# A three-layer graph network: 52 edge blocks of 62 columns in place of 50 of 64 and a tail of 23, with a new order of the preparation's gathers

## What was changed

A block is now 62 columns, and `COLS` is rounded up to 3224, which is 52 blocks with no tail. The selected columns of a block stay 12 and 18, so the gathered ones fall to 50 and 44. The edge stage still works in 16 groups of 4 columns, in buffers 64 columns wide, whose last two columns are set to zero once; only the first 62 columns of a result are evacuated. The code of the tail is gone from every engine; the last three blocks, in which the last partition has few edges or none, load the edge attributes in parts. Two zeroing transfers have other piece sizes (8 columns in place of 11, and 13 pieces in place of 11).

In the preparation POOL gathers 40 of the 50 columns of block 0, then the 99 pieces of `dst`, then the last 10 columns (`LATE0`) of block 0, then scatters the node rows, and only then gathers block 1.

```diff
@@ -28,21 +28,21 @@
     HID = w1.shape[1]
-    COLS = -(-E // P)
+    CB = 62
+    COLS = -(-E // (P * CB)) * CB
     EP = P * COLS
...
     NREAL = N - (P - 1) * NCOL
-    CB = 64
     NB = COLS // CB
-    TAIL = COLS - NB * CB
     ROUNDS = NB // 2
-    assert NB == 2 * ROUNDS and 0 < TAIL and REAL > (NB - 1) * CB and REAL < NB * CB
+    WB = REAL // CB
+    assert NB == 2 * ROUNDS and REAL > 0 and 4 < WB < NB
     assert 0 < NREAL < NCOL and EP + NP < 1 << 24
     GW = 4
-    GB = CB // GW
-    GT = -(-TAIL // GW)
+    GB = -(-CB // GW)
+    WIDE = GB * GW
     HW = 18
@@ -55,6 +55,7 @@
     PG0 = CB - KG0
+    LATE0 = 10
     VG = 4
@@ -80,9 +81,10 @@
     AHEAD = 4
-    ZW = 586
+    ZW = 496
+    ZR = 8
     assert EARLY == 2 and NV % 3 == 0 and all(c0 % 4 == 0 for c0, _ in QUARTERS)
-    assert COLS % 11 == 0 and 2 * COLS == 11 * ZW
+    assert COLS % ZR == 0 and 2 * COLS == 13 * ZW and ZR * D <= ZW
     LOADS = 7 + 3 * 6
...
@@ -498,7 +500,7 @@
 
-                n = CB if b < NB else TAIL
+                n = CB
                 for rows in (slice(0, 112), slice(112, P - 1)):
@@ -521,10 +523,10 @@
             def whole_columns(table):
-                return bass.AP(tensor=table.tensor, offset=0, ap=[[COLS * D, P], [D, (NB - 1) * CB], [1, D]])
+                return bass.AP(tensor=table.tensor, offset=0, ap=[[COLS * D, P], [D, WB * CB], [1, D]])
 
             def load_whole(k, j0):
-                from_edges(lambda table: sp.dma_start(slot0[k][:, :, 2 * D:3 * D], whole_columns(table)[:, bass.ds(j0, CB), :])
+                from_edges(lambda table: sp.dma_start(slot0[k][:, 0:CB, 2 * D:3 * D], whole_columns(table)[:, bass.ds(j0, CB), :])
                            .then_inc(s_ed[k], 16))
...
@@ -593,23 +595,23 @@
                     compared(1 - k, r * 2 + (k + 1))
-            for b in range(NB - 4, NB + 1):
+            for b in range(WB // 2 * 2 - 2, NB):
                 k = b % 2
-                if b + 3 <= NB:
-                    filled(1 - k, b + 1, (b + 1) * CB, CB if b + 3 < NB else TAIL)
-                if b + 1 <= NB:
-                    passed_max(1 - k, b - 1, (b - 1) * CB, CB if b + 1 < NB else TAIL)
+                if b + 3 < NB:
+                    filled(1 - k, b + 1, (b + 1) * CB, CB)
+                if b + 1 < NB:
+                    passed_max(1 - k, b - 1, (b - 1) * CB, CB)
                 else:
                     store_max(1 - k, (b - 1) * CB, CB, b)
-                if b + 2 <= NB:
+                if b + 2 < NB:
                     sp.wait_ge(s_t, (b + 1) * GB)
-                    if b + 2 < NB - 1:
+                    if b + 2 < WB:
                         load_whole(k, (b + 2) * CB)
...
                     compared(1 - k, b + 1)
-            store_max(NB % 2, NB * CB, TAIL, NB + 1)
+            store_max(1 - NB % 2, (NB - 1) * CB, CB, NB)
 
...
@@ -681,8 +683,7 @@
                 for k in range(2):
-                    one_round(k, (NB - 2 + k) * CB, ROUNDS * 16 * PG, done + NB - 1 + k, TAIL if k == 0 else 0)
-                store_sum(NB % 2, NB * CB, TAIL, done + NB + 1)
+                    one_round(k, (NB - 2 + k) * CB, ROUNDS * 16 * PG, done + NB - 1 + k, 0)
             sp.wait_ge(s_fin, len(QUARTERS))
@@ -788,25 +789,29 @@
             copy_index(1, CB, CB)
-            fetch(0, 0, PG0, 0, None, None, 0)
+            pool.wait_ge(s_index, 1)
+            pool.sem_inc(s_begun, 1)
+            for j in range(PG0 - LATE0):
+                gather_one(slot0[0][:, j, 0:D], x, index[:, 0, j:j + 1], s_xs[0])
             pool.wait_ge(s_rows, 1)
...
                 gather_one(fine[:, c, :], dst_d.rearrange("p (i w) -> (p i) w", w=W), fine_i[:, c:c + 1], s_fine)
-            fetch(1, CB, PG0, 1, 16 * PG0, None, CB)
+            for j in range(PG0 - LATE0, PG0):
+                gather_one(slot0[0][:, j, 0:D], x, index[:, 0, j:j + 1], s_xs[0])
             pool.wait_ge(s_x, 48)
...
             gather_one(x0[:, :], x, dst0_i[:, :], s_x0)
+            fetch(1, CB, PG0, 1, 16 * PG0, None, CB)
             with pool.Fori(1, ROUNDS - 1) as r:
...
             fetch(0, (NB - 2) * CB, PG0, NB - 2, (ROUNDS - 1) * 16 * PG0, (NB - 3) * GB, CB)
-            fetch(1, (NB - 1) * CB, PG0, NB - 1, ROUNDS * 16 * PG0, (NB - 2) * GB, TAIL)
-            fetch(0, NB * CB, TAIL, NB, None, (NB - 1) * GB, 0)
-            pool.wait_ge(s_st0[0], 16 * (ROUNDS + 1))
+            fetch(1, (NB - 1) * CB, PG0, NB - 1, None, (NB - 2) * GB, 0)
+            pool.wait_ge(s_st0[0], 16 * ROUNDS)
             pool.wait_ge(s_st0[1], 16 * ROUNDS)
@@ -827,10 +832,7 @@
                         gather(table_d, k, PG, lambda j: slotg[k][:, j, :], s_g[l][k])
-                pool.wait_ge(s_ind[0], loaded(l, 0, 16 * (ROUNDS + 1)))
                 pool.wait_ge(s_st[0], loaded(l, 0, 16 * ROUNDS))
-                gather(table_d, 0, TAIL, lambda j: slotg[0][:, j, :], s_g[l][0])
-                pool.wait_ge(s_st[0], loaded(l, 0, 16 * (ROUNDS + 1)))
                 pool.wait_ge(s_st[1], loaded(l, 1, 16 * ROUNDS))
@@ -934,13 +936,16 @@
             block0(1, 16 * PG0, 16, GB, 1, CB, 2 * KG0, 2 * KP0)
-            with pe.Fori(1, ROUNDS - 1) as r:
+            with pe.Fori(1, WB // 2) as r:
                 for k in range(2):
...
                            r * (2 * KG0) + (k + 1) * KG0, r * (2 * KP0) + (k + 1) * KP0)
-            block0(0, ROUNDS * 16 * PG0, ROUNDS * 16, (NB - 2) * GB, NB - 2, CB, (NB - 1) * KG0, (NB - 1) * KP0)
-            block0(1, ROUNDS * 16 * PG0, (ROUNDS - 1) * 16 + 48, (NB - 1) * GB, NB - 1, CB)
-            block0(0, ROUNDS * 16 * PG0 + 16 * TAIL, ROUNDS * 16 + 32, NB * GB, NB, TAIL)
+            attrs = [WB // 2 * 16] * 2
+            for b in range(WB // 2 * 2, NB):
+                k = b % 2
+                attrs[k] += 16 if b < WB else 48 if b * CB < REAL else 32
+                block0(k, (b // 2 + 1) * (16 * PG0), attrs[k], b * GB, b, CB,
+                       (b + 1) * KG0 if b + 1 < NB else None, (b + 1) * KP0 if b + 1 < NB else None)
 
@@ -1028,10 +1033,10 @@
             act.wait_ge(s_zs, 1)
-            act.dma_start(xd_v.rearrange("p (a j) f -> p a (j f)", j=11),
-                          zeros[:, 0:11 * D].unsqueeze(1).broadcast_to([P, COLS // 11, 11 * D])).then_inc(s_zero, 16)
+            act.dma_start(xd_v.rearrange("p (a j) f -> p a (j f)", j=ZR),
+                          zeros[:, 0:ZR * D].unsqueeze(1).broadcast_to([P, COLS // ZR, ZR * D])).then_inc(s_zero, 16)
             act.dma_start(ad_v.rearrange("p j h -> p (j h)").rearrange("p (a z) -> p a z", z=ZW),
-                          zeros.unsqueeze(1).broadcast_to([P, 11, ZW])).then_inc(s_zero, 16)
+                          zeros.unsqueeze(1).broadcast_to([P, 13, ZW])).then_inc(s_zero, 16)
 
@@ -1072,7 +1077,7 @@
                         m = (i - 2) // VG - 1 if i < groups + 2 else pieces - 1
-                        j0, j1 = m * VG * GW, min((m + 1) * VG * GW, groups * GW)
+                        j0, j1 = m * VG * GW, min((m + 1) * VG * GW, n)
                         act.wait_ge(s_vp, (0 if base is None else base) + min((m + 1) * VG, groups))
...
@@ -1297,6 +1300,8 @@
 
+            for k in range(2):
+                mark(dve.memset(slot0[k][:, CB:WIDE, :], 0.0))
             mark(dve.memset(coarse_up, 0.0))
@@ -1482,10 +1487,8 @@
             window0(0, NB - 2, ROUNDS * 16, (NB - 1) * KG0, (ROUNDS - 1) * 16)
-            fill(0, TAIL, (ROUNDS + 1) * 16, NB, range(D))
             maxima(0, CB, ROUNDS * 16, NB - 2, (NB - 1) * VG, range(D))
             maxima(1, CB, ROUNDS * 16, NB - 1, NB * VG, range(D))
-            maxima(0, TAIL, (ROUNDS + 1) * 16, NB, NB * VG + 2, range(D))
 
...
@@ -1725,8 +1728,7 @@
                 window(ROUNDS - 1, 0, ahead=False)
-                blockg(1, CB, ROUNDS * 16 * PG, done + NB - 1, first + NB * KP, n1=TAIL, use1=(ROUNDS + 1) * 16)
-                blockg(0, TAIL, ROUNDS * 16 * PG + 16 * TAIL, done + NB)
+                blockg(1, CB, ROUNDS * 16 * PG, done + NB - 1, first + NB * KP)
 
...
                 dve.tensor_copy(mrep[:, :].rearrange("p (h k) -> p h k", h=2),

```

More of the change, by code:

```diff
@@ L144, in gnn_program @@
         adb = over("adb", digit_at, [P, 2, CB, 2], F32)
[L145 to L148, removed]
+        flagb = over("flagb", digit_at + 4 * WIDE * 4, [P, 2, 2, CB], F32)
+        onehot_t = over("onehot_t", digit_at + 8 * WIDE * 4, [P, RT, C2, 2 * P], F32R)
+        keyb = over("keyb", digit_at + 8 * WIDE * 4 + RT * 2 * C2 * P * 4, [P, 2, KG, P], F16)
+        assert 8 * WIDE * 4 + RT * 2 * C2 * P * 4 + 2 * KG * P * 2 <= 2 * COLS * 4
         same0 = over("same0", digit_at, [P, 2, CB], F32)
-        reset0 = over("reset0", digit_at + 2 * CB * 4, [P, 2, CB], F32)
-        keyb0 = over("keyb0", digit_at + 8 * CB * 4 + RT * 2 * C2 * P * 4, [P, 2, KG0, P], F16)
-        picked0 = over("picked0", digit_at + 8 * CB * 4 + RT * 2 * C2 * P * 4 + 2 * KG0 * P * 2, [P, D, C1], F32)
+        reset0 = over("reset0", digit_at + 2 * WIDE * 4, [P, 2, CB], F32)
```

(26 more changed lines are left out.)

## The program it belongs to

```python
# edge stage
e_feat = concat([x[src], x[dst], edge_attr])          # 412500 x 96
v = relu(e_feat @ W1 + b1) @ W2 + b2                  # 96 -> 64 -> 32
x = layernorm(x + maximum(segment_max(v, dst), x))

# three attention layers (2, 2 and 1 heads)
h = x @ W.T
logits = leaky_relu(a_s[src] + a_d[dst])
m = segment_max(logits, dst)
ex = exp(logits - m[dst])
alpha = ex / (segment_sum(ex, dst)[dst] + 1e-16)
out = segment_sum(alpha * h[src], dst) + bias
# tanh scale, ELU and clip between the layers; at the end layernorm(x + out)
```

## The kernel as it stood

| | before |
|---|---|
| median of 3 runs | 13661.65 us (13658.35 to 13662.0) |
| the profiled execution's own time | 13664.41 us |
| its span in the profile | 13662.5 us |
| PE busy | 11654.3 us (85%), 56329 matmuls |
| POOL busy | 10151.9 us (74%), 10563 instructions |
| ACT busy | 8573.3 us (63%) |
| DVE busy | 7350.0 us (54%) |
| of PE: selection matmuls of the layers (L989) | 8381.3 us, x37800 |
| of PE: selection matmuls of the edge stage (L882) | 1915.4 us, x8400 |
| of POOL: gathers of the layers (L756) | 6716.6 us, x6969 |
| of POOL: gathers of the edge stage (L756) | 2517.9 us, x2623 |

### Profiler output for the unedited kernel

One profiled execution on the slowest core, in us unless ns is written; L12 is line 12 of the kernel. 1 busy time (PEld: TensorE's weight loads), 2 busy tenths in 40 slices (PEclk: granted clock), 3 DMA queues, 4 the chain that ended last, 5 costly groups with the idle time before them and its releaser, 6 DMA issues. The chain is left out here.

```text
span 13662.5 us, 180514 instructions
## 1 busy us (share of the span) xinstructions
PE 11654.3 (85%) x56329; PEld 9834.4 (72%) x56329; DVE 7350.0 (54%) x16439; ACT 8573.3 (63%) x15277; POOL 10151.9 (74%) x10563
## 2 busy tenths in 40 slices
PE   2699999999948999999946999999983899999993
PEld 1577777777737888888835888888872788888883
DVE  2344454444435666666644666666652566666664
ACT  0466666666636777777734777777762677777772
POOL 6577777777777777777777777777777777777776
PEclk9899999999968999999977999999996999999996
DMA  6122222222211211222211222112211122222121
GB/s 223 49 66 65 65 65 69 65 65 65 59 29 44 49 46 45 49 49 49 48 37 27 49 48 49 46 45 49 49 45 25 43 49 49 48 49 48 44 49 36
DMA packets 586441, 733.65 MB, mean 54 GB/s; under 512 B 279291, under 2 KB 499419, under 8 KB 553309
## 3 DMA queue, kind: packets, MB, share of 16 engines
q1 hardware_dynamic: 210059, 492.06, 11.8%
q0 software_dynamic: 335584, 184.08, 9.4%
q10 hardware_dynamic: 40688, 56.23, 1.2%
HBM read 428.25 MB, written 303.29 MB: 54 GB/s over the span
## 5 line engine op out<-in xcount | busy, mean ns | idle before, releaser
L989 PE MATMUL psum<-parts,onehot_t 128*128 128x476 f32 x37800 | 8381.3, 384 | 660.8 <-ACT onehot_t L1150 503.6
L989 PEld LDWEIGHTS psum<-parts,onehot_t 128*128 128x128 f32 x37800 | 7224.9, 192 | 1816.7 <-ACT onehot_t L1150 562.9
L756 POOL DMA_INDIRECT ringg<-table_d,index x6969 | 6716.6, 964 | 2123.8 <-issue 2111.0
L1144 ACT ACTIVATE apart<-keyb,iota_key 128x256 bf16<-128x256 f16 x9450 | 3902.0, 494 | 0.0
L1150 ACT ACTIVATE onehot_t<-apart,onesn 128x1792 fp32r<-128x1792 bf16 x1350 | 2422.5, 1794 | 1378.6 <-PE psum L989 1367.1
L756 POOL DMA_INDIRECT ring<-in_x,index x2623 | 2517.9, 960 | 979.4 <-issue 832.5
L1633 DVE TENSOR_TENSOR xt_sb<-psum,h_sb 128x952 f32<-128x952 f32 x1350 | 1537.2, 1139 | 1719.1 <-PE psum L989 1696.9
L882 PE MATMUL psum<-parts,onehot_t 128*128 128x448 f32 x8400 | 1915.4, 381 | 53.4 <-DVE parts L1406 53.4
L882 PEld LDWEIGHTS psum<-parts,onehot_t 128*128 128x128 f32 x8400 | 1605.3, 197 | 161.3 <-issue 53.8
L1637 DVE TENSOR_REDUCE ringg<-xt_sb 128x68 f32<-128x952 f32 x1350 | 1546.0, 1145 | 46.4
L1696 DVE TENSOR_TENSOR_SCAN ringg<-ex,sumc,ringg 128x64 f32<-128x64 f32 (+1 forms) x5202 | 1381.4, 334 | 5.4
(11 more groups left out here) (222 smaller groups left out, 4438.3 us busy)
## 6 DMA issues: line engine op xcount, KB each, us to landing
scan_d<-ringg SPq DMA_DIRECT2D x150, 1152.0 KB, 4.7
ringg<-table_d,index POOLq DMA_INDIRECT x6969
keyb<-keys_d SPq DMA_DIRECT2D x150, 576.0 KB, 5.7
xd_d<-ringg ACTq DMA_DIRECT2D x1, 51568.0 KB, 157.3
ringg<-xd_d SPq DMA_DIRECT2D x50, 1024.0 KB, 4.6
scan_d<-nd_all SPq DMA_DIRECT2D x50, 1024.0 KB, 4.3
ring<-in_edge_attr SPq DMA_DIRECT2D x49, 1024.0 KB, 11.3
ring<-in_x,index POOLq DMA_INDIRECT x2623
```

Source lines behind the costliest of these rows:

```text
L756: pool.indirect_dma_start(out=rows, out_offset=None, in_=table, in_offset=bass.IndirectOffsetOnAxis(ap=index, axis=0)).then_inc(signal, 16)
L989: last = pe.matmul(sel_ps[i % RS][:, t, :], onehot_t[:, (k0 + i) % RT, c, t * P:(t + 1) * P], parts[:, part, c * C1 * FG:(c + 1) * C1 * FG ...
L1144: last = act.activation(apart[:, i % RE, c, :], keys, ACT.Square, bias=iota_key[:, c:c + 1])
```

## Expected

GpSimd's gathers were taken to bound the layers and TensorE the edge stage, with the scatters late behind block 1's gathers in the preparation; -62 + 112 - 113 = -63 us gave 13,600 us, between 13,565 and 13,660 us.

## Timing with the edit

Change in run time: -0.4%.

The changed kernel took 13607.32 us (median of 6 runs, 13603.91 to 13615.95), the kernel before 13661.83 us in the same runs. The ratio is 0.996, its 95% interval 0.9948 to 0.9972: 54.5 us less, 0.4%. The profiled execution has a span of 13609.5 us.

A forecast was written before the change was run, and what follows sets the result against it.

The forecast's parts named there:

- The preparation's order: Preparation: scatters start near 243 us instead of 307.6 us, behind only ten gathers of block 0; -62 us, some lost to stores.
- The edge stage: Edge stage: TensorE sets 67.2 us a block, unchanged; two more blocks cost 134 us, the tail's end saves 22 us; +112 us.
- The layers: Attention layers: GpSimd's 2288 gathers replace 2323, saving 44 us, longer ending costs 6 us; -38 us a layer, -113 us in three.
- TensorE keeps up at 55.7 us: Layers: TensorE's 56.2 us a block hold about 1.8 us of slow start, which shrinks, so GpSimd's 55.7 us step holds.
- the path to the slower side: Layers, rival: TensorE limits at 56.5 us a block, layers gain nothing, about 13,720 us; slower overall was given 0.10.

## Review

### Why the prediction was right: 13,600 us forecast, 13,607 us measured

**The preparation's order (forecast -62 us, measured -61.7 us at the first spread).** The step was that the 98 scatters, which the first spread needs, stood behind the gathers of block 1, which nothing needs so early. Before, their indices were ready at 252.84 us and the first scatter started at 307.55 us; after, 243.10 and 244.20 us. The scatters started 63.4 us sooner, and from the first to the last they took 131.2 us in place of 129.7 us, so a little was lost, as forecast. The forecast gave the whole to the order; with the order put back in the changed kernel the first spread was done at 452.84 us, against 459.61 us before and 397.91 us after, so 55 us belong to the order and 7 us to the narrower block, which in the old order has four gathers fewer ahead of the scatters. The new order put alone into the kernel before had its first spread done at 399.24 us and took 13600.6 us against 13662.6 us: with the order in place the narrower block adds only 1.3 us.

**The edge stage (forecast +112 us, measured +122.3 us).** The step was that TensorE sets the block's length there, that its work per block doesn't shrink (168 selection matmuls, 16 groups), and that two more blocks are paid in full. POOL's gathers went from 52 to 50 a block and its busy share from 736.33 to 710.10 us in 1000 us, yet the block went from 67.40 to 67.63 us (48 blocks between the copies at the end of each spread): POOL was not the limit. Nor was TensorE alone: it was busy for 936.53 of 1000 us, and nearly all of the rest, 63.3 us, is its wait for the transposed columns that ScalarE copies for it, 3.9 us of it once a block. So what sets the block's length is TensorE together with this copy, and neither does less for a block of 62. What was off is the size: two blocks cost 2 x 67.4 = 135 us, the tail gives back 22.5 us (3819.92 - 3797.4), and the other 10 us are 0.2 us more in each of some 50 blocks. The forecast took the block's length to stay as it was; its 67.2 us, counted from the matmuls in one stretch of 1000 us, was also 0.2 us short of the 67.40 us that the copies give for the kernel before. This term holds nearly all of what the sum missed: it forecast 63 us less, and the profiled executions differ by 53 us. Cutting the attribute loads less finely, 226,529 packets in place of 590,305, left the step at 67.68 us, so the small pieces do not explain it.

**The layers (forecast -113 us, measured -116.2 us).** The step was that POOL's gathers set the step, 1.266 us each. They do: 790 in 1000 us before and after, 58.2 us for 46 and 55.7 us for 44. Two more gathers a block into a buffer that nothing reads, with everything else 62 columns wide, brought the step back to 58.1 us, and the kernel took 14016.9 us. With that, 2288 gathers in place of 2323 save 44 us a layer, and the longer last block and its store give back 7 us: POOL's wait before the first row of the join went from 14.68 to 21.83 us. Three times 37 us are 111 of the 116 us.

**TensorE keeps up at 55.7 us.** The forecast argued that its 56.2 us a block held slow matmuls behind a wait of 3.65 us, which would go with the wait. With two gathers left out TensorE was busy for 1000.00 us in 1000 us at granted clock 1.00 and took 54.3 us a block. So 1.4 us were free under the new step, and the path to the slower side (a step of 56.5 us) didn't open. Before, the granted clock was 0.98 in that stretch and matmuls followed each wait slowly: the row of 252 matmuls behind the 3.65 us took 56.19 us, not 54.3, and the granted clock was 0.72 in its first 6 us (6897 to 6903 us) and 1.00 in the next 47. In the changed kernel, behind a wait of 0.83 us, it stayed at 1.00. That is in line with the Trainium skill, "TensorE: Matmul & The Clock Gate", What's actually happening, by which the array is held at a lower clock after idleness and activity releases it.

**The main cause of the measured outcome** is the preparation's order. The blocks of 62 lose in the edge stage what they win in the layers: with the blocks alone the kernel took 13663.2 us against 13662.6 us before (ratio 1.0002, 0.9993 to 1.0012), with the order alone 13600.6 us (0.9955, 0.9939 to 0.9972), with both 13607.3 us (0.996).

What stays open: why the edge stage's block grew by 0.2 us. All five kernels with blocks of 62 columns have it, at 67.54 to 67.68 us. One sign is in the first 14 selection matmuls after TensorE's wait of 3.9 us in each block, for transposed columns that ScalarE copies to `xt_sb`. Between 1000 and 2400 us they took 4.0, 4.6, 5.2 and 5.2 us in turn before, 4.74 us in the mean, and up to 5.5 us after, 4.89 us in the mean, where 3.05 us is the length further on in a block. Their granted clock is low: 0.63 at 1007 to 1012 us of the kernel before, and 1.00 at 1013 to 1017 us. So about 0.15 of the 0.23 us lies in these slow matmuls; what lengthens them wasn't tried.

### What to carry to other kernels

When a block size changes, reckon each stage by its own limit: here the same two columns less saved 2.5 us a block where the gathers set the step and nothing where TensorE's work per block was fixed, and two more blocks were then paid in full. Ask of a queue in program order what nothing needs yet: 52 gathers of block 1 stood ahead of the scatters that the first block waited for, and moving them was worth more than all the new tiling. When two changes come together, time each alone: one of them may be worth nothing.

### What the runs showed of the hardware

Two columns off a strided load changed how it is cut: 128 partitions x 64 rows of 128 bytes, contiguous on the HBM side, went as 512 pieces of 2 KB, and 62 rows as 7936 pieces of 128 bytes. DMA share in the edge stage went from 0.30 to 0.35 at 64 GB/s, and the kernel's time didn't change (13610.9 against 13607.3 us). The Trainium skill, "DMA: Bandwidth & Descriptors", Specifications, puts the smallest transfer that reaches line rate at 512 bytes. The trace agrees in so far as the smaller pieces kept the engines busy longer for the same bytes; at a share of a third it wasn't the limit.

In the changed kernel's layers POOL's own time per gather was the limit, and not the transfers, whose share was 0.24: it issued 790 gathers in 1000 us, its instructions took 759.5 us of them, 0.96 us each, and 0.30 us lay between two, so no time was left in which it waited. Two gathers more or fewer for each block moved the kernel by 410 us up and 247 us down; with fewer, TensorE became the limit.
